# Second sorting pass of a graph kernel: duplicate corrections on VectorE instead of GpSimd, counts and picks placed later

### What is the reference?

```python
h = jnp.maximum(_layernorm(x, axis=-1), 0.0)          # x: 50000 x 128, float32
xx = _resmlp(h, w1[0], b1[0], w2[0], b2[0], wout[0])  # and MLPs 1 to 3, gathered by dst
xs = _resmlp(h, ..1..)[dst]; xp = _resmlp(h, ..2..)[dst]; xd = _resmlp(h, ..3..)[dst]
s = xx + segment_sum(gs * xs, src, n)                 # 12500 edges
p = segment_sum(gp * xp[:, None, :], src, n)
d = segment_sum(gd * xd[:, None, :], src, n)
pa, pb = split(p @ w_pp, 2); da, db = split(d @ w_pd, 2)
y = s + (pa * pb).sum(-2) + (da * db).sum(-2)
return x + _resmlp(y, w1[4], b1[4], w2[4], b2[4], wout[4])
```

### What does the change do?

For pass 1 the masking and the summing of the equality table move from four GpSimd operations to two on VectorE (a product and a reduction), and the comparison that makes the table moves from step 50 to step 52 of VectorE's loop. The one-hot counts of pass 1 are added two groups at each half step from (50, 0) to (53, 0), the seeds follow at the second point of step 53, the base product is at step 54, and the first picks, all later chunks and the pace of the scatters are one or two steps later than before. The normalisation steps of the batch of block 56 lose their special place (two steps, 53 and 54) and are spread over steps 50 to 54. For pass 0 the order of instructions stays.

```diff
--- before.py
+++ after.py
@@ -260,9 +260,9 @@
         class Pass:
 
 
-            def __init__(self, n, made_at, counted_at, seeded_at, based_at, picked_at, chunks, alone, dram, width):
+            def __init__(self, n, made_at, counted_at, seeded_at, picked_at, chunks, alone, dram, width):
                 self.n, self.made_at, self.counted_at, self.seeded_at = n, made_at, counted_at, seeded_at
-                self.based_at, self.picked_at = based_at, picked_at
+                self.picked_at = picked_at
                 self.chunks, self.scatters, self.alone, self.dram, self.width = chunks, chunks, alone, dram, width
 
             def chunk(self, k, lag=0):
@@ -282,9 +282,9 @@
             BANK_X = (psum[0], psum[1], psum[2], psum[6])
             BANK_A, BANK_COUNT, BANK_RUN, BANK_O = psum[3], psum[4], psum[5], psum[7]
             places = ((1, 0), (1, 1), (2, 0), (2, 1), (2, 1), (3, 0), (3, 1), (3, 1), (3, 1), (4, 0), (4, 0), (4, 0), (4, 0), (4, 0))
-            again = ((49, 1), (50, 0), (50, 1)) + ((51, 0),) * 2 + ((51, 1),) * 2 + ((52, 0),) * 3 + ((52, 1),) * 4
-            passes = (Pass(0, {0: (0, 14)}, places, (4, 1), (5, 0), 3, 5, (0, 5), by_low, LOW),
-                      Pass(1, {49: (0, 14)}, again, (53, 0), (53, 1), 52, 53, (49, 54), by_src, HIGH))
+            again = tuple(p for p in ((50, 0), (50, 1), (51, 0), (51, 1), (52, 0), (52, 1), (53, 0)) for _ in range(2))
+            passes = (Pass(0, {0: (0, 14)}, places, 4, 3, 5, (0, 5), by_low, LOW),
+                      Pass(1, {49: (0, 14)}, again, 53, 54, 54, (49, 54), by_src, HIGH))
             LN_OPS = 20
             LARGE = 32
             batches = [(b, 4) for b in range(0, LARGE, 4)] + [(b, min(8, NB - b)) for b in range(LARGE, NB, 8)]
@@ -333,8 +333,6 @@
                         todo = {3: range(1, CH + 1), 4: range(CH + 1, LN_OPS + 1)}
                     else:
                         first, steps = (b - 5, 4) if b <= LARGE else (b - 6, 5)
-                        if any(ps.n and first <= ps.picked_at < first + steps for ps in passes):
-                            first, steps = passes[1].picked_at + 1, 2
                         each = -(-LN_OPS // steps)
                         todo = {first + n: range(1 + each * n, 1 + min(each * (n + 1), LN_OPS)) for n in range(steps)}
                     if B and k in todo:
@@ -480,19 +478,6 @@
                     else:
                         pool.wait_ge(b_done, min(half // 2 - 2, NK))
 
-                def corrections(n):
-
-                    same = equal[:, :, :, :].rearrange("p c j i -> p (c j) i")
-                    pool.wait_ge(s_equal, 4 * n + 1)
-                    nc.gpsimd.tensor_tensor(equal[:, :, :, :], equal[:, :, :, :],
-                                            earlier[:, :, :].unsqueeze(1).to_broadcast([P, CHUNKS, CH, CH]), ALU.mult).then_inc(s_equal, 1)
-                    pool.wait_ge(s_equal, 4 * n + 2)
-                    nc.gpsimd.tensor_tensor(same[:, :, 0:3], same[:, :, 0:3], same[:, :, 3:6], ALU.add).then_inc(s_equal, 1)
-                    pool.wait_ge(s_equal, 4 * n + 3)
-                    nc.gpsimd.tensor_tensor(same[:, :, 0], same[:, :, 0], same[:, :, 1], ALU.add).then_inc(s_equal, 1)
-                    pool.wait_ge(s_equal, 4 * n + 4)
-                    nc.gpsimd.tensor_tensor(corr[:, :], same[:, :, 0], same[:, :, 2], ALU.add).then_inc(s_corr, 1)
-
                 def scatter(ps, c):
                     pool.wait_ge(s_rank, ps.n * CHUNKS + c + 1)
                     for j in range(CH):
@@ -521,7 +506,16 @@
                 nc.gpsimd.memset(padrow[:, :, :], 0.0)
                 nc.gpsimd.memset(base[:, 0:1], 0.0).then_inc(s_cst, 1)
                 pool.wait_ge(s_cst, 4)
-                corrections(0)
+                pool.wait_ge(s_equal, 1)
+                nc.gpsimd.tensor_tensor(equal[:, :, :, :], equal[:, :, :, :],
+                                        earlier[:, :, :].unsqueeze(1).to_broadcast([P, CHUNKS, CH, CH]), ALU.mult).then_inc(s_equal, 1)
+                same = equal[:, :, :, :].rearrange("p c j i -> p (c j) i")
+                pool.wait_ge(s_equal, 2)
+                nc.gpsimd.tensor_tensor(same[:, :, 0:3], same[:, :, 0:3], same[:, :, 3:6], ALU.add).then_inc(s_equal, 1)
+                pool.wait_ge(s_equal, 3)
+                nc.gpsimd.tensor_tensor(same[:, :, 0], same[:, :, 0], same[:, :, 1], ALU.add).then_inc(s_equal, 1)
+                pool.wait_ge(s_equal, 4)
+                nc.gpsimd.tensor_tensor(corr[:, :], same[:, :, 0], same[:, :, 2], ALU.add).then_inc(s_corr, 1)
                 nc.gpsimd.memset(padrow[:, :, 0:1], float(PAD)).then_inc(s_cst, 1)
                 pool.wait_ge(s_edges, 16 * N_REST)
                 pool.wait_ge(s_oh, T // OH)
@@ -540,7 +534,6 @@
                 for s in s_back:
                     pool.wait_ge(s, 16)
                 pool.wait_ge(s_init, 16 * (-(-SPARE // TB) + len(groups) + ND))
-                corrections(1)
                 for c in range(CHUNKS):
                     scatter(passes[1], c)
                 for s in s_scat:
@@ -649,6 +642,14 @@
                     nc.vector.tensor_copy(digit_f[:, lo:hi], digit_i[:, lo:hi]).then_inc(s_digit, 1)
                     dve.wait_ge(s_digit, steps + 2)
 
+                def corrections(ps):
+
+                    dve.wait_ge(s_equal, 4 + 1)
+                    nc.vector.tensor_tensor(equal[:, :, :, :], equal[:, :, :, :],
+                                            earlier[:, :, :].unsqueeze(1).to_broadcast([P, CHUNKS, CH, CH]), ALU.mult).then_inc(s_equal, 1)
+                    dve.wait_ge(s_equal, 4 + 2)
+                    nc.vector.tensor_reduce(corr[:, :], equal[:, :, :, :].rearrange("p c j i -> p (c j) i"), AX.X, ALU.add).then_inc(s_corr, 1)
+
                 def onehots(ps, k, between):
 
                     for g in range(*ps.made_at[k]):
@@ -711,8 +712,6 @@
 
                 for k in range(NB):
                     blocks, todo, pick = stats_at(k), norm_steps_at(k), picks_at(k)
-                    if k == max(passes[1].made_at) + 1:
-                        same_digits(1)
 
                     def next_norm_step():
 
@@ -733,6 +732,9 @@
                     for ps in passes:
                         if k in ps.made_at:
                             onehots(ps, k, next_norm_step)
+                        if ps.n and k == max(ps.made_at) + 3:
+                            same_digits(ps.n)
+                            corrections(ps)
                     while todo:
                         next_norm_step()
                     if pick:
@@ -835,18 +837,6 @@
                     nc.tensor.matmul(BANK_COUNT[:, 0:ps.width], ones_h[:, :], counts_h[:, 0:ps.width], start=True, **start).then_inc(s_total, 1)
                     nc.tensor.matmul(BANK_RUN[:, 0:ps.width], before_h[:, :], counts_h[:, 0:ps.width], start=True, **start)
 
-                def bases(ps):
-                    pe.wait_ge(s_base, ps.n + 1)
-                    nc.tensor.matmul(BANK_RUN[:, 0:ps.width], ident[:, :], base[:, 0:ps.width], start=False, **start).then_inc(s_run, 1)
-
-                def seeds_or_bases(place):
-
-                    for ps in passes:
-                        if place == ps.seeded_at:
-                            seeds(ps)
-                        if place == ps.based_at:
-                            bases(ps)
-
                 def running(ps, c):
 
                     pe.wait_ge(s_pick, (ps.n * CHUNKS + c) * CH)
@@ -866,9 +856,11 @@
                             last = nc.tensor.matmul(BANK_X[k % 4][:, j * P:(j + 1) * P], xn[:, k % 4, j, :], ident[:, :],
                                                     start=j == 0, stop=False, is_transpose=True, skip_group_check=True)
                         last.then_inc(xT_done, 1)
-                    seeds_or_bases((k, 0))
                     for ps in passes:
-                        if ps.chunk(k):
+                        if k == ps.chunks:
+                            pe.wait_ge(s_base, ps.n + 1)
+                            nc.tensor.matmul(BANK_RUN[:, 0:ps.width], ident[:, :], base[:, 0:ps.width], start=False, **start).then_inc(s_run, 1)
+                        elif ps.chunk(k):
                             running(ps, ps.chunk(k))
                     if 0 <= k - 1 < NK:
                         pe.wait_ge(s1_done, k)
@@ -885,7 +877,9 @@
                         pe.wait_ge(s2_done, k - 1)
                         nc.tensor.matmul(BANK_X[(k - 2) % 4][:, :], w2_sb[:, m, :], s2[:, (k - 2) % 3, :], start=False, stop=True,
                                          skip_group_check=True).then_inc(b_done, 1)
-                    seeds_or_bases((k, 1))
+                    for ps in passes:
+                        if k == ps.seeded_at:
+                            seeds(ps)
                     if 0 <= k - 3 < NA:
                         pe.wait_ge(s3_done, k - 2)
                         if k >= 4:
```

### What does the profiler show before the change?

One profiled execution on the slowest core, in us unless ns is written; L12 is line 12 of the kernel. 1 busy time (PEld: TensorE's weight loads), 2 busy tenths in 40 slices (PEclk: granted clock), 3 DMA queues, 4 the chain that ended last, 5 costly groups with the idle time before them and its releaser, 6 DMA issues.

```text
span 1185.5 us, 22908 instructions
## 1 busy us (share of the span) xinstructions
PE 1090.7 (92%) x6267; PEld 712.9 (60%) x6267; DVE 689.5 (58%) x2413; ACT 736.7 (62%) x1379; POOL 467.8 (39%) x433
## 2 busy tenths in 40 slices
PE   4878998988899759999999999999979999999998
PEld 2655665755566426666666666666736666666665
DVE  8966876766666225656566656665633444444432
ACT  4657788966778725665665555566536666666664
POOL 2455666054666452566556556555430000000000
PEclk9989999998999979999999999999999999999999
DMA  9667677855674443665555555554538999999984
GB/s 264 213 209 233 217 230 226 293 170 163 199 227 166 154 90 66 119 126 100 106 100 104 98 100 105 99 102 93 101 69 237 284 272 273 274 271 272 269 276 142
DMA packets 319187, 210.81 MB, mean 178 GB/s; under 512 B 204084, under 2 KB 240830, under 8 KB 318963
## 3 DMA queue, kind: packets, MB, share of 16 engines
q1 hardware_dynamic: 280770, 164.67, 50.3%
q0 software_dynamic: 24208, 19.29, 10.2%
q10 hardware_dynamic: 14112, 25.70, 6.1%
HBM read 107.15 MB, written 102.42 MB: 177 GB/s over the span
## 4 chain that ended last, share of the span: by engine, by line
PE 82%; issue 6%; DVE 5%; ACT 3%; another core or an unknown queue 2%; DMA 2%; SPq 1%; POOL 0%; ACTq 0%; POOLq 0%; DVEq 0%
PE quad L1128 8%; PE bank L1142 7%; PE bank L1764 6%; PE quad L1134 5%; PE quad L879 5%; PE bank L1774 5%; PE bank L894 5%; PE bank L1840 4%; PE quad L886 4%; PE bank L1841 4%; PE bank L1810 3%; PE quad L866 2%; PE quad L1117 2%; PE quad L1850 2%
## 5 line engine op out<-in xcount | busy, mean ns | idle before, releaser
L1416 POOL DMA_INDIRECT node_sums<-rowout,row_i x98 | 154.8, 1580 | 49.6 <-issue 28.3
L74 POOL DMA_INDIRECT yin<-node_h,er x98 | 98.8, 1008 | 162.7 <-DMA nxt<-edges_by_src 128.2
L1049 DVE TENSOR_TENSOR rowout<-bank,xin 128x512 f32<-128x512 f32 x98 | 67.8, 692 | 142.7 <-PE bank L1142 141.7
L894 PEld LDWEIGHTS bank<-wo_sb,s 128*128 128x128 f32 x720 | 95.4, 195 | 61.5 <-issue 61.5
L1142 PEld LDWEIGHTS bank<-wo_sb,s 128*128 128x128 f32 x784 | 102.8, 191 | 47.8 <-issue 47.8
L1468 DVE SCALAR_TENSOR_TENSOR h<-bank,b_sb,hT 128x512 f32<-128x512 f32 (+1 forms) x75 | 55.5, 740 | 121.5 <-PE bank L1774 115.2
L501 POOL DMA_INDIRECT edges_by_low<-pay,rank_i x98 | 97.1, 991 | 69.7 <-issue 28.6
L501 POOL DMA_INDIRECT edges_by_src<-pay,rank_i x98 | 97.9, 999 | 65.9 <-issue 20.1
L779 ACT ACTIVATE xn<-xin,nbias,rnorm 128x128 f32<-128x128 f32 x222 | 106.7, 494 | 12.8 <-DVE nbias L611 10.4
L676 DVE SCALAR_TENSOR_TENSOR picked<-bank,onehot 128x256 bf16<-128x256 f32 (+1 forms) x196 | 67.6, 387 | 77.6 <-remote 37.4
L894 PE MATMUL bank<-wo_sb,s 128*128 128x128 f32 x720 | 98.1, 280 | 13.1 <-ACT rowout L818 9.7
(11 more groups left out here) (208 smaller groups left out, 2250.5 us busy)
## 6 DMA issues: line engine op xcount, KB each, us to landing
xin<-in_x_dram SPq DMA_DIRECT2D x196, 256.0 KB
node_h<-xn SPq DMA_DIRECT2D x98, 256.0 KB
out_dram<-rowout ACTq DMA_DIRECT2D x98, 256.0 KB
node_sums<-rowout SPq DMA_DIRECT2D x90, 256.0 KB
yin<-node_sums SPq DMA_DIRECT2D x53, 256.0 KB, 3.7
yin<-node_sums SPq DMA_DIRECT2D x180, 64.0 KB, 3.2
src_in_every_row<-edge_src_row SPq DMA_DIRECT2D x24, 256.0 KB
border_sums_by_tile<-border_sums SPq DMA_DIRECT2D x24, 256.0 KB, 2.1
```

Source lines behind the costliest of these rows:

```text
L74: pool.indirect_dma_start(out=xg[:, s, j, :], out_offset=None, in_=x, in_offset=bass.IndirectOffsetOnAxis(ap=er[:, s, j, 1:2].bitcast(mybi ...
L894: last = nc.tensor.matmul(BANK_O[:, j * P:(j + 1) * P], s3[:, (k - 3) % 3, j * P:(j + 1) * P], wo_sb[:, m, :], start=True, stop=True)
L1416: nc.gpsimd.indirect_dma_start(out=ysum, out_offset=bass.IndirectOffsetOnAxis(ap=row_i[:, t % 2, j:j + 1], axis=0), in_=urow[:, t % 2, j, ...
```

### How fast was the old version?

| what | value |
|---|---|
| time, median of 3 runs | 1188.69 us (1187.96 to 1188.9) |
| profiled execution: its own time | 1188.9 us |
| profiled execution: span | 1185.5 us |
| mean granted TensorE clock | 0.976 |
| PE busy | 1090.7 us, 92% of the span |
| DVE busy | 689.5 us, 58% |
| ACT busy | 736.7 us, 62% |
| POOL busy | 467.8 us, 39% |
| POOL scatters of the two passes (L501) | 97.1 us and 97.9 us, 98 each |
| DVE picks (L676) | 67.6 us busy, 77.6 us idle before them |

### Faster or slower?

Run time went up by 0.65%.

The changed kernel takes 1198.89 us (median of 20 runs), the kernel before, run beside it on the same chips, 1190.93 us (20 runs). The ratio is 1.0065, 95% interval 1.0048 to 1.0082: slower by 0.65%, and outside the range of the prediction. Single runs spread from 1190.77 to 1204.37 us after and from 1186.9 to 1196.88 us before. The profiled execution after, with its own time of 1192.66 us and a span of 1189.2 us, is among the quick ones, so its trace shows where the time went better than how much.

What follows compares the result with a forecast made beforehand. TensorE bounds the node stage until about 243 us, then finished stores and VectorE's normalisation in turns. +1 us at VectorE, less 0.4 us of waits, some taken back, gave about +0.3 us: 1189.0 us, between 1185.5 and 1193.0 us.

Steps and rivals of the forecast that it cites:

- taking the work from GpSimd buys nothing: Second sorting pass: four GpSimd operations on the equality table removed, the first of 1.54 us; no gain, GpSimd idled 25.01 us.
- 0.4 us off for the base product: TensorE, counts of the second sorting pass: base product a step later hides about 0.4 us of its waits.
- the new VectorE operations at 1.7 us: VectorE: product over 686 elements, about 0.87 us, and a reduction of about as much, together some 1.7 us.
- the read of the counts at about 242 us: Last counts end roughly 1.5 us later, so VectorE reads them at about 242 instead of 240.30 us.
- the start of the subtraction for block 56 near 252.9 us: VectorE, behind stats, normalisation steps, comparison, two new operations and seven picks: near 252.9 instead of 250.14 us.
- the rectified block 56 near 254.4 us: Node stage: block 56 ready for TensorE's transposes near 254.4 us; these started at 253.33 us before.
- The step that failed: Block 56: of 2.7 us VectorE lateness only about 1 us shows, as a store held TensorE; later store waits absorb part.
- its sum of +0.3 us: Whole kernel: +1 us at VectorE, less 0.4 us of waits, some of it taken back: about +0.3 us.
- The hold at block 56: TensorE's transposes of block 56, at 253.33 us before, were said to be held by a store rather than by VectorE.
- The rival that the prediction named: Scatters starting 7 us later free queues for stores around 250 us; stage ends 3 us sooner, 1185.5 us; faster by over 0.2%: 0.23.
- The prediction's account of the end of the node stage: Last scatter lands near 409.5 us; first edge rows' load, at 412.07 us before, stood behind the last node stores.
- not near 405.5: Scatters run one block later: the last would start near 405.5 instead of 402.52 us.

### Why was the prediction wrong?

**The main cause.** The first picks of the second sorting pass, and with them GpSimd's first scatter to DRAM, came 7.5 us later (253.18 instead of 245.72 us), while the pace that they have to keep with TensorE moved by one step only, so that more of them ran beside the blocks that follow. By the medians this late start is most of the loss. With nothing changed but a wait that holds the first scatter until TensorE has transposed block 56 (a block is 512 nodes, one step of the node stage), the kernel before took 1.0044 times its time (1.0019 to 1.0068), of the 1.0065 (1.0048 to 1.0082) measured for the whole change. In the kernel before, six scatters run beside blocks 54 and 55. With the change one does, and the next nine blocks, 56 to 65, take 48.2 instead of 43.3 us, with 27 scatters beginning beside them instead of 24, the first eleven back to back; with the scatter held and nothing else changed they take 48.5 us. In the four traces whose first scatter kept its place, 5.7 to 6.3 us after block 53, the node stage ended 171.7 to 172.1 us after block 53; in the five where it came 11 to 14 us after it, 176.6 to 182.1 us. The cause was shown by putting the late start into the kernel before; no run gave the changed kernel its early start back.

**Where the 7.5 us come from.** The counts were read 1.38 us later, since they now end in TensorE's step 53 instead of step 52. From that read to the ranks it took 4.97 us before (240.30 to 245.27) and 10.44 us after (241.68 to 252.12): the comparison and the two new operations make 2.6 us of the difference, the stats and normalisation steps that now stand ahead of the picks most of the rest. With the corrections back on GpSimd and the rest of the change kept, the first scatter still came 11.0 us after block 53 instead of 5.7, and the kernel still took 1.0056 times the time (1.0028 to 1.0084).

**Point by point.** The prediction said that taking the work from GpSimd buys nothing, as it had idled 25.01 us. That fits: with only the corrections moved to VectorE, at a place where it had time to spare, the ratio was 1.0016 (0.9993 to 1.0039).

It took 0.4 us off for the base product, which comes a step later and should hide some of TensorE's waits. The traces do not show this gain: from block 48 to block 55 it took 31.03 us with the change and 30.83 us before, 0.2 us more.

It put the new VectorE operations at 1.7 us, the read of the counts at about 242 us and the start of the subtraction for block 56 near 252.9 us. Measured were 1.74 us, 241.68 and 252.23 us. It put the rectified block 56 near 254.4 us; TensorE began its transposes at 253.82 us. All of that was right within 0.7 us.

The step that failed comes after these. The prediction said that only about 1 us of this shows at block 56, because a store held TensorE there anyway, and that later waits take part of it back; and it gave the scatters, which start later too, no cost in its sum of +0.3 us. Block 56 was indeed only 0.49 us late. But block 58 was 6.30 us late (267.78 instead of 261.48 us), block 65 5.41 us (302.00 instead of 296.59 us), and the load of the first edge rows 5.43 us: little was taken back, and the scatters that hang on VectorE's ranks were the larger cost. Delaying VectorE alone by 2.68 us, with the scatters in place, was hidden in the trace (ratio 1.0014, 0.9994 to 1.0035, TensorE standing still 3.02 us at block 56); delaying the scatters alone was not (1.0044). The argument from slack was good for VectorE's own work and wrong for what its result starts elsewhere.

The hold at block 56 was also misread. TensorE's transposes at 253.33 us followed ScalarE's share of the block, which stood behind an activation that had waited 1.53 us before 252.17 us for something outside the engines; by the code that activation waits for TensorE's results alone and for no store. And this wait is no fixed feature of the kernel. In the traces of two kernels whose scatters also began at the old place, one with only the corrections on VectorE and one with only the later chunks and pace, block 56 followed block 55 after 4.6 and 4.4 us instead of 6.0, yet block 65 came 57.2 and 56.2 us after block 53, much as in the kernel before (56.6 us). So single waits change place from trace to trace, and one of them is no safe cover for new lateness. With the change block 65 came 63.1 us after block 53, and with only the first scatter held 60.2 us.

The rival that the prediction named had the sign wrong. It said that scatters which start 7 us later leave the queues free and end the stage 3 us sooner. With only the first scatter held the blocks do run ahead at first (block 58 at 257.83 us, 261.48 us before), but ScalarE then waits 8.48 us at a copy that by the code waits for the store of four blocks earlier, and the load of the first edge rows comes 4.5 us later.

The prediction's account of the end of the node stage held in its cause: the load of the first edge rows still stands behind the last stores of h (issued until 417.2 us) and not behind the last scatter. From the transposes of block 93 to that load it took 8.6 us before (403.43 to 412.07) and 8.8 us after (408.68 to 417.50). The times were later than predicted, since the whole stage was: the last scatter started at 410.85 us, not near 405.5.

**What stays open.** How late scatters cost the blocks is not settled. Two accounts are left: the burst in which they catch up with their pace, or that the first ones no longer run beside blocks which are held up anyway. A start just as late with the rest spread evenly gave 1.0021 (1.0001 to 1.0042): between both, and not clearly apart from the 1.0044 of the start that was only held. So a late start by itself may cost less than a late start with the burst behind it. Against the second account speaks that in two of the four traces with an early first scatter blocks 54 and 55 were hardly held up at all: from block 54 to block 56 they took 7.9 and 8.1 us, as with no scatter beside them (7.9 us). What the waits are made of that the trace puts to no engine of the kernel ("remote") was not found either: some are at a copy that by the code waits for the store of four blocks earlier, others at activations that by the code wait for TensorE's results alone. The rest of the loss, 1.0065 against 1.0044, is too small for these intervals; in single traces the corrections on VectorE account for about 2 us (node stage 178.6 us against 176.6 us after block 53). The spread normalisation steps, which stand ahead of the first picks, were not put back alone in any run, and the late VectorE and the late scatters were not put together into the kernel before.

### What carries over to other kernels?

Slack of an engine is only half of the question: ask also what work its result starts elsewhere, and beside what that work ran until now. Before a wait in the trace is counted as cover for new lateness, ask what causes it, and look for it in a second trace: here the wait of 1.53 us at block 56 was missing in two others. And where work is paced against another engine, a late start compresses it: with the first scatter held, 17 ran back to back at the start, against 7 before.

### What did the runs show of the hardware?

A scatter row of GpSimd doesn't lengthen when the node blocks suffer: most take 0.95 or 0.96 us and a few up to 1.7 us, in the kernel before as in the changed one, and back to back one starts every 1.26 us, also while the other engines stand still. The row is not the transfer: for the first gather of the edge stage the last row begins at 418.77 us and lasts 0.94 us, while the chain of waits of the kernel before has the data at 421.22 us:

```profile
414.96 0.99 POOL yin L74
416.26 0.95 POOL yin L74
417.52 0.94 POOL yin L74
418.77 2.45 DMA yin<-node_h,er
```

The Trainium skill, page "Perfetto Trace Analysis", section "DMA Instruction — SWDGE (GPSIMD)", says that the profiler's end of such an instruction is when the last descriptor is written and not when the data has moved; these rows agree with it (0.94 us against 2.45 us).

Standing still also costs TensorE its clock. From 250 to 300 us the granted clock was 0.90 before and 0.83 in the changed kernel, and full with the scatters spread evenly; at 267.78 us, after 5.62 us without a matmul, four transposes took 1.09 us instead of 0.60, and from 268 to 272 us the granted clock was 0.50, the lower of its two levels (1.2 GHz). In the windows of the kernel before, the changed kernel and the one with held and spread scatters (columns: stretch, its length, busy time of PE, PEld, DVE, ACT and POOL, granted clock, DMA share, GB/s):

```profile
250.00:300.00 50.00, 39.49 (x195) 26.47 (x194) 28.05 (x152) 31.89 (x62) 28.24 (x29) 0.90 0.54 175
```

```profile
250.00:300.00 50.00, 35.84 (x166) 24.35 (x165) 26.05 (x145) 28.43 (x55) 27.19 (x28) 0.83 0.45 149
```

```profile
250.00:300.00 50.00, 43.36 (x234) 29.14 (x235) 36.92 (x206) 36.33 (x73) 30.27 (x30) 1.00 0.65 207
```

The slower clock is a part of what a standstill costs, not its cause here: in the changed kernel it was 1.00 from 262 to 266 us, where TensorE stood still, and fell after that.
